# Layer norm statistics in an earlier stage, a residual step of VectorE, unread TensorE products dropped and a new instruction order in the local attention stage

## The diff under test

- The statistics of the first layer norm (mean and variance, variance plus epsilon on DVE, the power -0.5 on POOL) are computed in the first stage, four passes behind the tile, and kept for all 32 tiles. The second stage begins with the normalisation itself. Variance plus epsilon is now a `tensor_scalar` in place of a `scalar_tensor_tensor`.
- The residual after the second norm, `h2 + (h2 - mean) * r`, is computed as `h2 * (1 + r) - mean * r`: a step on 128x2 values and one pass over 128x192, both on DVE. Before, it was one pass on DVE and one on POOL.
- `keep_busy` is dropped.
- PE, ACT, DVE, POOL and the DMA queue of SyncE get other orders in the second stage; the two writes of a tile's relative scores now both stand ahead of the read of the tile before.

```diff
...
-        self.coef = sb("l_norm_coefficients", [128, 3, 2])
+        self.coef = sb("l_norm_coefficients", [128, 4, 2])
...
+        self.stats1 = sb("l_stats1", [128, 2, 6])
+        self.mv1 = sb("l_meanvar1", [128, NT, 2])
+        self.arg1 = sb("l_arg1", [128, 2])
+        self.r1 = sb("l_rstd1", [128, NT])
+        self.idle = sb("l_idle1", [128, 1])
+        self.power = sb("l_minus_half", [128, 1])
+        self.have_power = c.enter_context(nc.semaphore("l_minus_half_set"))
+        self.counted = c.enter_context(nc.semaphore("l_stats1_done"))
+        self.averaged = c.enter_context(nc.semaphore("l_meanvar1_done"))
+        self.argued = c.enter_context(nc.semaphore("l_arg1_done"))
+        self.normal = c.enter_context(nc.semaphore("l_rstd1_done"))
...
+            def stats_1(n):
+                if not here(n):
+                    return
+                dve.wait_ge(s_h, n + 1)
+                nc.vector.bn_stats(lw.stats1[:, n % 2, :], hall[:, n * D:(n + 1) * D]).then_inc(lw.counted, 1)
...
+            def meanvar_1(n):
+                if not here(n):
+                    return
+                dve.wait_ge(lw.counted, n + 1)
+                nc.vector.memset(lw.idle[:, :], 0.0)
+                nc.vector.bn_aggr(lw.mv1[:, n, :], lw.stats1[:, n % 2, :]).then_inc(lw.averaged, 1)
...
+            def arg_1(n):
...
+                if not here(n):
+                    return
+                dve.wait_ge(lw.averaged, n + 1)
+                wait(dve, lw.normal, n - 1)
+                nc.vector.tensor_scalar(lw.arg1[:, n % 2:n % 2 + 1], lw.mv1[:, n, 1:2], 1.0, EPS, ALU.mult, ALU.add)\
+                  .then_inc(lw.argued, 1)
...
             def copy_v(n, t):
...
-            for c in range(NT + 3):
+            for c in range(NT + 4):
...
+                stats_1(c - 4)
...
+                meanvar_1(c - 4)
...
+                arg_1(c - 4)
...
         def _(pool):
...
+            nc.gpsimd.memset(lw.power[:, :], -0.5).then_inc(lw.have_power, 1)
...
-            for c in range(NT + 2):
+            def power_1(n):
+                if not here(n):
+                    return
+                if n == 0:
+                    pool.wait_ge(lw.have_power, 1)
+                pool.wait_ge(lw.argued, n + 1)
+                nc.gpsimd.tensor_tensor(lw.r1[:, n:n + 1], lw.arg1[:, n % 2:n % 2 + 1], lw.power[:, :], ALU.pow)\
+                  .then_inc(lw.normal, 1)
...
+            for c in range(NT + 4):
...
+                power_1(c - 4)
...
-        mv2 = sb("l_meanvar2", [128, 2, 2])
+        mv2 = sb("l_one_meanvar2", [128, 2, 3])
...
-        hn = sb("l_hn", [128, 2, D])
+        hn = sb("l_residual_terms", [128, 2, 2])
...
-            for c in range(NT + 5):
-                write_rel(c - 1, 1)
+            for c in range(NT + 1):
...
+                write_rel(c, 1)
...
-            def keep_busy(n):
...
-                if not here(n):
-                    return
-                for m in range(2):
-                    nc.tensor.matmul(psQ[:, m * 128:(m + 1) * 128], lw.before[:, :], lw.ones[:, :],
-                                     start=True, stop=True)
...
-            pe.wait_ge(s_fix, 5)
-            for c in range(NT + 6):
-                project_out(c - 5)
+            pe.wait_ge(s_fix, 6)
+            for c in range(NT + 7):
+                project_out(c - 6)
+                transpose_t(c - 7)
+                project_v(c - 1)
+                transpose_last(c - 5)
                 score(c - 1, 0)
-                keep_busy(c - 1)
+                gates(c - 7)
+                weigh(c - 5)
+                score(c - 1, 1)
                 transpose_xn(c)
-                keep_busy(c - 1)
+                positions(c - 7)
+                project_qk(c)
                 transpose_first(c - 4)
-                transpose_t(c - 6)
-                score(c - 1, 1)
-                transpose_last(c - 4)
-                keep_busy(c - 1)
-                gates(c - 6)
-                weigh(c - 4)
-                project_qk(c)
-                project_v(c)
-                positions(c - 6)
...
         @block.scalar
         def _(act):
...
-            act.wait_ge(s_fix, 5)
+            act.wait_ge(s_fix, 6)
             for c in range(NT + 7):
-                scale_row(c - 6)
-                gate_exp(c - 7)
-                copy_v(c - 1)
+                copy_k(c - 1)
+                copy_pT_first(c - 5)
+                pad_q(c - 1, 0)
+                copy_tT(c - 7)
+                exps(c - 4)
+                copy_pT_last(c - 5)
                 copy_scores(c - 1, 0, 0)
                 copy_scores(c - 1, 0, 1)
                 copy_scores(c - 1, 0, 2)
-                copy_pT_first(c - 4)
+                copy_v(c - 1)
+                select_first(c - 5)
+                gate_exp(c - 7)
                 copy_xnT(c)
-                copy_tT(c - 6)
-                copy_pT_last(c - 4)
                 copy_scores(c - 1, 1, 0)
                 copy_scores(c - 1, 1, 1)
                 copy_scores(c - 1, 1, 2)
-                select_first(c - 4)
-                exps(c - 3)
-                copy_k(c)
+                scale_row(c - 6)
                 pad_q(c, 1)
-                pad_q(c, 0)
...
         @block.vector
         def _(dve):
             stages.wait_first(dve)
             dve.wait_ge(lw.loaded, lw.count)
-            dve.wait_ge(s_fix, 5)
+            dve.wait_ge(s_fix, 6)
...
             def carry(n):
...
-            def stats_1(n):
-                if not here(n):
-                    return
-                nc.vector.bn_stats(stats1[:, n % 2, :], hall[:, n * D:(n + 1) * D]).then_inc(s_st1, 1)
...
-            def meanvar_1(n):
-                if not here(n):
-                    return
-                dve.wait_ge(s_st1, n + 1)
-                wait(dve, s_xn, n - 1)
-                carry(0)
-                nc.vector.bn_aggr(mv1[:, n % 2, :], stats1[:, n % 2, :]).then_inc(s_ag1, 1)
...
-            def arg_1(n):
...
-                if not here(n):
-                    return
-                dve.wait_ge(s_ag1, n + 1)
-                wait(dve, s_r1, n - 1)
-                nc.vector.scalar_tensor_tensor(out=arg1[:, n % 2:n % 2 + 1], in0=coef[:, 0, 0:1],
-                                               scalar=mv1[:, n % 2, 1:2], in1=coef[:, 1, 0:1],
-                                               op0=ALU.mult, op1=ALU.add).then_inc(s_arg1, 1)
...
             def norm_1(n):
...
-                dve.wait_ge(s_r1, n + 1)
+                dve.wait_ge(lw.normal, n + 1)
...
-                                               scalar=mv1[:, n % 2, 0:1],
-                                               in1=r1[:, n % 2:n % 2 + 1].broadcast_to([128, D]),
+                                               scalar=lw.mv1[:, n, 0:1],
+                                               in1=lw.r1[:, n:n + 1].broadcast_to([128, D]),
...
             def zt(n):
...
-                nc.vector.bn_aggr(mv2[:, n % 2, :], stats2[:, n % 2, :]).then_inc(s_ag2, 1)
+                nc.vector.bn_aggr(mv2[:, n % 2, 1:3], stats2[:, n % 2, :]).then_inc(s_ag2, 1)
...
             def arg_2(n):
...
-                nc.vector.scalar_tensor_tensor(out=arg2[:, n % 2, :], in0=coef[:, 0, :], scalar=mv2[:, n % 2, 1:2],
+                nc.vector.scalar_tensor_tensor(out=arg2[:, n % 2, :], in0=coef[:, 0, :], scalar=mv2[:, n % 2, 2:3],
...
             def scale_h(n):
...
-                nc.vector.scalar_tensor_tensor(out=hs[:, n % 2, :], in0=h2[:, n % 2, :], scalar=mv2[:, n % 2, 0:1],
+                nc.vector.scalar_tensor_tensor(out=hs[:, n % 2, :], in0=h2[:, n % 2, :], scalar=mv2[:, n % 2, 1:2],
...
-            def norm_2(n):
+            def residual_terms(n):
...
-                wait(dve, s_hall, n - 1)
-                nc.vector.scalar_tensor_tensor(out=hn[:, n % 2, :], in0=h2[:, n % 2, :], scalar=mv2[:, n % 2, 0:1],
-                                               in1=r2[:, n % 2, 0:1].broadcast_to([128, D]),
-                                               op0=ALU.subtract, op1=ALU.mult).then_inc(s_hn, 1)
+                nc.vector.scalar_tensor_tensor(out=hn[:, n % 2, :], in0=mv2[:, n % 2, 0:2], scalar=r2[:, n % 2, 0:1],
+                                               in1=coef[:, 3, :], op0=ALU.mult, op1=ALU.add).then_inc(s_hn, 1)
...
+            def keep_h(n):
+                if not here(n):
+                    return
+                dve.wait_ge(s_hn, n + 1)
+                nc.vector.tensor_scalar(hall[:, n * D:(n + 1) * D], h2[:, n % 2, :], hn[:, n % 2, 0:1],
+                                        hn[:, n % 2, 1:2], ALU.mult, ALU.subtract).then_inc(s_hall, 1)
...
             def best_gates(n):
...
-                nc.vector.scalar_tensor_tensor(out=less[:, n % 2, :], in0=best[:, n % 2, 0:TOPK],
-                                               scalar=best[:, n % 2, 0:1], in1=lw.ones[:, 0:TOPK],
-                                               op0=ALU.subtract, op1=ALU.mult).then_inc(s_less, 1)
```

(89 more changed lines are left out.)

## What the kernel has to compute

```python
h = tok_attention(x)                    # pooled queries, 12 heads, x is 64 x 256 x 192, h is 64 x 64 x 192
h = h + local_attention(layernorm(h))   # relative positions, 12 heads of 16
n = layernorm(h)
t = n * rsqrt(mean(n * n) + EPS) * scale
g = t @ gate_w.T + gate_b               # 16 experts
vals, idx = top_k(g, 4); w = softmax(vals)
out = n + sum_over_chosen(w * expert(t))    # each expert: w1, swiglu, w2
h = h + out
```

## Where the time went without the edit

| | |
|---|---|
| time, median of 3 runs | 1177.93 us (1177.29 to 1179.07) |
| profiled execution, its own time | 1180.68 us |
| its span | 1178.9 us |
| PE busy | 1093.5 us (93%) |
| DVE busy | 967.2 us (82%) |
| ACT busy | 828.0 us (70%) |
| POOL busy | 678.3 us (58%) |
| chain that ended last | PE 86%, DMA 3%, POOL 3%, issue 2%, DVE 2%, ACT 1% |

### Its profile

One profiled execution on the slowest core, in us unless ns is written; L12 is line 12 of the kernel. 1 busy time (PEld: TensorE's weight loads), 2 busy tenths in 40 slices (PEclk: granted clock), 3 DMA queues, 4 the chain that ended last, 5 costly groups with the idle time before them and its releaser, 6 DMA issues.

```text
span 1178.9 us, 32567 instructions
## 1 busy us (share of the span) xinstructions
PE 1093.5 (93%) x9444; PEld 938.1 (80%) x9444; DVE 967.2 (82%) x3001; ACT 828.0 (70%) x2606; POOL 678.3 (58%) x998
## 2 busy tenths in 40 slices
PE   5999999999999999799999999986099999999967
PEld 4778887888777887688888888875099999999954
DVE  3888888888888887268999999885789999999944
ACT  3777777777777776378888888864777777777731
POOL 3555565555555555225888888885635454555530
PEclk8999999999999999799999999985599999999979
DMA  6334443344333433265666666651854444444449
GB/s 216 147 146 165 159 171 146 146 149 159 149 146 146 163 146 124 71 159 136 167 171 168 173 163 175 173 137 63 306 127 125 125 124 124 125 126 123 119 184 387
DMA packets 182530, 183.57 MB, mean 156 GB/s; under 512 B 83925, under 2 KB 162343, under 8 KB 177112
## 3 DMA queue, kind: packets, MB, share of 16 engines
q1 hardware_dynamic: 168968, 154.33, 42.4%
q0 software_dynamic: 13392, 27.17, 6.7%
HBM read 73.06 MB, written 108.37 MB: 154 GB/s over the span
## 4 chain that ended last, share of the span: by engine, by line
PE 86%; DMA 3%; POOL 3%; issue 2%; DVE 2%; ACT 1%; SPq 1%; POOLq 0%; DVEq 0%; ACTq 0%
PE p_psA L317 10%; PE p_psT L397 8%; PE p_psS L381 7%; PE p_psO L416 5%; PE l_psS L908 5%; PE l_psQ L989 4%; PE l_psQ L883 3%; PE l_psO L942 3%; PE l_psQ L885 2%; DMA e_w<-expert_out 2%; PE p_psA L356 2%; PE e_psF L1683 2%; POOL slot_rows L1479 2%; PE e_psF L1688 2%; PE e_psF L1685 2%
## 5 line engine op out<-in xcount | busy, mean ns | idle before, releaser
L1918 POOL DMA_INDIRECT expert_out<-e_y,e_target x144 | 138.6, 963 | 139.2 <-ACT e_y L1781 130.4
L690 POOL TENSOR_SCALAR p_p<-p_p,p_inv 128x256 f32<-128x256 f32 x384 | 193.8, 522 | 2.0
L476 ACT ACTIVATE p_p<-p_psS,p_negmax 128x256 f32<-128x256 f32 x384 | 176.5, 472 | 8.4 <-DVE p_negmax L576 8.3
L1479 POOL DMA_INDIRECT slot_rows<-l_row,l_sloti x128 | 149.0, 1164 | 33.6 <-issue 33.0
L576 DVE TENSOR_REDUCE p_negmax<-p_psS 128x2 f32<-128x512 f32 x192 | 123.0, 682 | 24.0 <-PE p_psS L381 23.9
L688 POOL TENSOR_TENSOR p_idle<-p_inv 128x1 f32<-128x1 f32 x64 | 12.5, 195 | 196.3 <-DVE p_inv L584 196.3
L397 PE MATMUL p_psT<-ident,p_p 128*128 128x128 f32 x768 | 109.4, 279 | 1.9 <-ACT p_pT L497 1.9
L497 ACT ACTIVATE p_pT<-p_psT 128x512 f32<-128x512 f32 x128 | 76.7, 599 | 45.0 <-PE p_psT L397 44.9
L397 PEld LDWEIGHTS p_psT<-ident,p_p 128*128 128x128 f32 x768 | 87.3, 141 | 20.4 <-issue 16.7
L1756 ACT ACTIVATE e_x_high<-e_psX 128x256 fp32r<-128x256 f32 x144 | 55.3, 384 | 60.7 <-PE e_psX L1679 56.0
L489 ACT ACTIVATE p_kT<-p_psA,p_bqk 128x512 f32<-128x512 f32 x64 | 43.8, 684 | 75.1 <-PE p_psA L317 75.0
(11 more groups left out here) (220 smaller groups left out, 3739.7 us busy)
## 6 DMA issues: line engine op xcount, KB each, us to landing
slot_rows<-p_blank SPq DMA_DIRECT2D x33, 1568.0 KB, 5.3
rel_scratch<-l_sq SPq DMA_DIRECT2D x64, 384.0 KB
e_row<-slot_rows SPq DMA_DIRECT2D x144, 96.0 KB
l_bias<-rel_scratch SPq DMA_DIRECT2D x128, 96.0 KB
e_w<-expert_out SPq DMA_DIRECT2D x8, 1536.0 KB, 26.9
p_x<-in_xT SPq DMA_DIRECT2D x32, 256.0 KB, 2.9
p_x<-in_xT SPq DMA_DIRECT2D x64, 128.0 KB, 3.1
e_row<-slot_rows SPq DMA_DIRECT2D x144, 34.0 KB
```

Of the source, the lines that this page charges most:

```text
L476: last = nc.scalar.activation(p[:, b, j, :], psS[u][:, g, :], ACT.Exp, bias=negmax[:, b, j:j + 1], scale=1.0, accum_out=total[:, b, j:j + 1])
L690: last = nc.gpsimd.tensor_scalar(p[:, b, j, :], p[:, b, j, :], inv[:, b, j:j + 1], 1.0, ALU.mult, ALU.mult)
L1479: self.nc.gpsimd.indirect_dma_start(self.slots[:, :], bass.IndirectOffsetOnAxis(self.sloti[:, n, j:j + 1], 0), self.row[:, n % KEEP, j, :] ...
L1918: nc.gpsimd.indirect_dma_start(places[:, :], bass.IndirectOffsetOnAxis(target[:, k:k + 1], 0), y[:, k % 4, :], None).then_inc(s_sent[k % 4 ...
```

## Forecast, written ahead of the run

POOL was to bound the second stage at 8.4 us per tile: 23 to 26 tiles at 1.1 us give 25 to 29 us, plus perhaps 3, less 3 and 1 to 2, net about 27 us; 1151 us, range 1138 to 1172.

## Measured

Change in run time: +2.7%.

The change made the kernel slower: 1211.08 us (1208.58 to 1212.23) against 1178.5 us, a ratio of 1.0274 with a 95% interval of 1.0254 to 1.0295. The profiled execution took 1208.58 us, with a span of 1206.8 us. The prediction was 1151 us, within 1138 to 1172.

A forecast was written before the change was run, and what follows sets the result against it.

The forecast's parts named there:

- TensorE and GpSimd are both full at 9.5 us per tile: Second stage before the change: PE busy 220.00 of 220 us, POOL 195.65 plus issue time; period 220/23, about 9.5 us.
- GpSimd then sets the period at 8.4 us, VectorE falls to about 7: Second stage after the change: POOL 9.5 - 1.15 = 8.4 us per tile, PE about 7.6, DVE about 7.
- a loop of waits in the new order: Second stage, milder miss: the new order closes a loop of waits over 8.4 us, giving back part of the gain.
- the 1.01 us of the argument step: Second stage, DVE: variance plus epsilon, counted as 1.01 us of work removed per tile.
- Slower if the clock drops once the products leave gaps, about 1195 us, 12%: Second stage: half clock for a fifth of it makes PE's 7.6 us per tile 15, some 45 us more; slower 0.12.
- the 27 us gain: Whole kernel: forecast net gain of about 27 us, after the charges for the statistics and one more PE pass.
- The filling passes: Second stage's early passes, which send no rows yet and hang on PE and DVE: perhaps 3 us more gain.
- The move of the statistics costs 3 us: First stage: under 1.5 us of new work per tile against DVE's 2.1 us spare, PE full; charged 3 us.
- a later row maximum: First stage: PE is full there too, and a later row maximum delays it; reason for the 3 us charge.
- One more pass of TensorE's pipeline, 1 to 2 us: Second stage: one more pass of PE's pipeline, charged at 1 to 2 us.

## Afterwards

### Why the prediction was wrong

**What made the kernel slower.** In the second stage's new order VectorE is held behind GpSimd's (POOL's) 1.48 us softmax step at a place where the mask for TensorE (it marks each token's chosen experts) is still to come. TensorE waits in order for that mask, and without the unread products nothing fills the gap; behind it the granted clock falls from 1.00 to 0.50, 2.4 to 1.2 GHz. With four unread matmuls put into this one gap the changed kernel took 1189.42 us instead of 1211.08, its clock was 1.00, and the second stage's passes took 19.2 us less. With GpSimd's step cut to a sixth of its width instead (the other five sixths left at a constant), and no unread products, it took 1170.04 us, again at a clock of 1.00. The whole difference of 27.9 us between the profiled spans is 5.9 us of the moved statistics, about 4.2 us of the new order's first passes (515.2 against 511.0 us at the first bias add), 19.2 us of gap and half clock, less 2.4 us that the passes gain otherwise, plus 1.0 us behind them.

**"TensorE and GpSimd are both full at 9.5 us per tile": right, but VectorE stood close behind.** With the statistics moved and the products left in, GpSimd and VectorE had less to do and the period stayed at 9.5 us. With only the products dropped in the old order it was 9.1 to 9.4 us while the clock held, and the engine then full was VectorE, 178.01 of 180 us, about 1.3 us per tile of it in two stretched steps; GpSimd was busy 155.64 us.

**"GpSimd then sets the period at 8.4 us, VectorE falls to about 7": this step failed.** The changed kernel's passes took 9.3 and 10.9 us, and VectorE was busy 199.62 of 220 us, 9.1 us per tile. The forecast had no term for VectorE being held behind GpSimd, and a loop of waits in the new order stood in it only as a milder miss. It took the 1.01 us of the argument step (variance plus epsilon), a step over 128x1 values, for work that the change removes. Most of it was a wait. The timeline of the kernel before has the step at the start of the second stage, with no softmax step of GpSimd running, and in steady work beside one:

```profile
480.40 0.22 DVE L1165 SCALAR_TENSOR_TENSOR l_arg<-l_norm_coefficients,l_meanvar 128x1 f32<-128x1 f32 x1
...
641.65 1.46 POOL L1398 TENSOR_TENSOR l_p<-l_z,l_inv 128x768 f32<-128x768 f32 x1
...
642.13 1.00 DVE L1165 SCALAR_TENSOR_TENSOR l_arg<-l_norm_coefficients,l_meanvar 128x1 f32<-128x1 f32 x1
```

The last two end within 0.02 us of each other. In the first stage, where it became a step with one input, the same argument took 0.14 us. In the old order the hold did leave with the step: with only the statistics moved no VectorE step was stretched, and VectorE was busy 164.46 of 210 us, 7.4 us per tile. The new order brought it back, larger, because it puts other steps beside GpSimd's: with the gap filled the scaling of the centred row took 2.26 us instead of 0.41 us. VectorE's pass is then 206.13/210 of 9.3 us, 9.1 us, not 7, and this is what bounded the kernel with the gap filled. GpSimd itself needed less than the forecast 8.4 us: its busy time fell from 195.65 us in 23 tiles to 147.07 us in 22, from 8.5 to 6.7 us per tile (7.3 us with the 13.6 us of issue time ahead of its DMAs), partly because an indirect DMA instruction took 1042 ns on average instead of 1165.

With GpSimd's step cut short VectorE fell to 191.57/210 of 8.4 us, 7.7 us, and the period to 8.4 us. That this is the forecast number is luck: GpSimd was busy 141.34 of 210 us there, and the nearly full engine was TensorE with 204.61. The Trainium skill, page "SBUF — State Buffer", section "Who interferes with whom", says that a VectorE instruction with two SBUF inputs contends with a GpSimd instruction that reads SBUF, and that a `tensor_reduce` does not. The trace agrees on most steps: with the short GpSimd step the mask's reduction ran its usual 0.25 us inside it,

```profile
640.21 0.48 POOL L1401 TENSOR_TENSOR l_p<-l_z,l_inv 128x128 f32<-128x128 f32 x1
640.36 0.25 DVE L1317 TENSOR_REDUCE l_mask<-l_onehot 128x16 f32<-128x64 f32 x1
```

and with only the statistics moved a step with one input in PSUM kept its 0.22 us beside the long one. The held steps were ones with two inputs in SBUF (the argument, the centred row, and, with the mask put first, the one-hot step at 1.19 us on average), but also two with one tensor input: a `tensor_scalar`, 1.14 us on average in the changed kernel, and, in the old order without the products, the cast of the places, up to 1.77 us. Why a held step begins some 0.6 us ahead of the GpSimd step that it waits for, no run shows; spans on GpSimd are rough.

**"Slower if the clock drops once the products leave gaps, about 1195 us, 12%": the mechanism was right, its chance and its size were not.** It was put as a drop to half for a fifth of the stage behind the gaps that the products leave, at a cost of some 45 us. The share was about right: a mean of 0.91 between 1.00 and 0.50 is half clock for 18% of the stretch. The cost was not: filling the gap gave back 19.2 us. The 1195 us came within 16 us of the measured time by luck, as the 27 us gain that it was counted from did not arrive either. TensorE was busy 199.50 of 220 us (91%) in the changed kernel with a clock of 0.91, and 166.04 of 180 us (92%) with a clock of 1.00 in the old order without the products. These shares are not the same load, for a busy share counts slowed matmuls in full: the trace has 1961 matmuls in the 220 us, 8.9 per us, and 1765 in the 180 us, 9.8 per us. The changed kernel idles in one piece in most passes, 18.7 us in 21 waits for the mask; the largest wait of the other is 13.1 us in 21. The filling passes, where the forecast gained 3 us, show the same: from 500 to 540 us the clock was 0.61 after the change, and 1.00 with all products back; the first four intervals between bias adds sum to 41.5 us and 35.4 us, against 35.3 us before the change. The Trainium skill, page "TensorE: Matmul & The Clock Gate", section "What's actually happening", names the two levels and ties them to how busy TensorE has recently been; the trace agrees on the levels, 1.00 and 0.50, and in the steady passes shows the fall only behind gaps. Whether the length of a gap, its place or the smaller load around it decides was not told apart: not every gap was followed by a fall.

**"The move of the statistics costs 3 us": too small by half.** Alone it cost 6.1 us by the end of the first stage and made the kernel 5.8 us slower. That is 0.19 us per tile, though VectorE's new steps fit into its spare 2.1 us. TensorE, busy 60.00 of 60 us in each 60 us from 60 to 420 us before, is busy 59.72 to 59.78 us with the statistics moved, so a pass now has small waits; these are under a third of the 0.19 us, and no run shows what makes up the rest. The forecast's reason, a later row maximum, was not tested by itself. The statistics bought no earlier start of the second stage either: that stage began 6 us later and ran as before.

**"One more pass of TensorE's pipeline, 1 to 2 us": also too small.** With the clock kept up by all products, the new order still reached its first bias add at 515.8 us, 4.8 us behind the kernel that had only the statistics moved (511.0 us).

### What to carry to other kernels

A step that is far longer than its size allows is a wait: find the instruction of the other engine that ends with it before booking it as a saving. Whether such a wait goes with the step depends on the order: here it went when the step beside GpSimd's then read PSUM, and came back, more than twice as long, when a new order put other steps there. Before fillers are dropped, look for the idle pieces that each pass will have, and read a busy share only together with the clock. Where two engines are equally full, relieving one gains little or nothing (the period stayed at 9.5 us, or fell to between 9.1 and 9.4), and relieving both shows the third, so sum up all engines with their holds in.

### What the hardware showed that was not expected

Adding four matmuls per tile that nothing reads made a kernel 22 us faster (1211.08 to 1189.42 us). In the old order without fillers one idle piece of 1.8 us was followed by some 20 us at half clock, with TensorE busy in every one of them, and by two passes of 13 us; the steady passes ahead of it, from 560 to 740 us, ran at full clock. Nine of ten runs of that kernel spread from 1171.44 to 1188.31 us, and one took 1199.4.
